# Tree products dealt out anew among two engines in the third loop, and another order of two woven programs in the second loop

## What was changed

Loop 3: the 48 units of a batch get other spots and, at 13 more of them, VectorE multiplies where ScalarE did (17 of 48 instead of 4). Spots before a normalisation's result (`f1_n`, `f1_n2`, `a2_n`, `f2_n`) lose a unit here and there and go to VectorE. Of the units at `f1_lead` ScalarE does two behind its stack instead of ahead of it, of `f1_rt` two behind `f1_w96T`; the unit of `f1_rows` and that of `a2_rows` come behind the copy of the row maxima. Of the five units at `f2_path` ScalarE does two behind the gelu. A new spot, `a2_probs`, has three units between the probabilities of `a2`, and `f2_turned` has two ahead of the batch's last products, in place of `f2_end` behind them. Loop 2: `front` gives the stack 56.5 planned units of time where it had 50, the scores 53 where it had about 74, and stretches what follows by 1.25 where it had 1.05; `back` runs to its own time 40 at a rate of 1.4 and goes on at 110 at a rate of 1.25, where it ran through at 1.28.

```diff
--- before.py
+++ after.py
@@ -863,7 +863,7 @@
                 yield at((5.3, 7.2)[s])
                 high(s)
             if side:
-                side(act, "f1_lead")
+                side(act, "f1_lead", 0, 3)
             for s in range(nt):
                 for n, later in zip(STACK_OF[0], (1.1, 3.2, 5.2)):
                     yield at(FIRST + STEP * s + later)
@@ -878,6 +878,8 @@
                         act.wait_ge(chan(f"{tag}_stack{i}", None).full, len(STACK_OF[i]) * (batch[0] * nt + s + 1))
                     high(s + 2)
             act.drain().then_inc(S(f"{tag}_stacked"), 1)
+            if side:
+                side(act, "f1_lead", 3)
 
         def dve_stack(dve, tag, nt, at):
 
@@ -1007,13 +1009,15 @@
             for i in range(3):
                 sp.dma_start(Q6[96 + i:97 + i, 0:NH * ne, :], MR[NH * ne * i:NH * ne * (i + 1), :]).then_inc(S(f"{tag}_mplaced"), 16)
 
-        def attend_act(act, tag, ne, at):
+        def attend_act(act, tag, ne, at, side=None):
             yield at(MAXIMA + 1)
             M = chan(f"{tag}_mrows", None)
             ps, w = M.get()
             act.wait_ge(M.full, w)
             act.activation(MR[0:3 * NH * ne, :].rearrange("p (c n) -> p c n", c=2), ps[0:3 * NH * ne, :, 0:CH],
                            ACT.Identity).then_inc(S(f"{tag}_mrow"), 1)
+            if side:
+                side(act, "f1_rows")
             SB = chan(f"{tag}_scoreT", None)
             ku = 0
             for e in range(ne):
@@ -1753,9 +1757,9 @@
             dve.drain()
 
         UNITS2 = 8 * T
-        SPOTS = dict(f1_n=2, f1_lead=5, f1_max=4, f1_rows=2, f1_place=2, f1_probs=2, f1_n2=3, f1_rt=5, f1_w96=4,
-                     a2_n=2, a2_parts=6, a2_rows=1, f2_n=3, f2_path=6, f2_end=1)
-        BY_DVE = ("f1_place", "f1_probs")
+        SPOTS = dict(f1_n=2, f1_lead=5, f1_max=4, f1_rows=1, f1_place=2, f1_probs=2, f1_n2=2, f1_rt=7, f1_w96=3,
+                     a2_n=2, a2_parts=5, a2_rows=1, a2_probs=3, f2_n=2, f2_path=5, f2_turned=2)
+        BY_DVE = ("f1_n", "f1_place", "f1_probs", "f1_n2", "a2_n", "a2_probs", "f2_n", "f2_turned")
         assert sum(SPOTS.values()) == UNITS2
 
         def units_of(spot, only=None):
@@ -1807,14 +1811,16 @@
             for k in units_of(spot, only):
                 tree_pe(pe, batch[0] - 1, k)
 
-        def side_act(act, spot):
-            if batch[0] > 0 and spot not in BY_DVE:
-                for k in units_of(spot):
+        def side_act(act, spot, a=0, b=None):
+            assert spot not in BY_DVE
+            if batch[0] > 0:
+                for k in units_of(spot)[a:b]:
                     tree_act(act, batch[0] - 1, k)
 
-        def side_dve(dve, spot):
+        def side_dve(dve, spot, a=0, b=None):
+            assert spot in BY_DVE
             if batch[0] > 0:
-                for k in units_of(spot):
+                for k in units_of(spot)[a:b]:
                     tree_dve(dve, batch[0] - 1, k)
 
         def tree_add_dve(dve, b):
@@ -1912,7 +1918,6 @@
             act.activation(wrq, PS[0:64, 4, 0:128], ACT.Identity)
             act.activation(wrk, PS[0:64, 5, 0:128], ACT.Identity)
             act.drain().then_inc(S("f1_wr"), 1)
-            side_act(act, "f1_n")
             A = chan("f1_proj", None)
             act_empty(act, A, F[0], D, scale=P("f1_ln1"), signal="f1_xT")
 
@@ -1925,22 +1930,22 @@
             straight(act_stack(act, "f1", 2, fill, natural, side_act))
             act_table(act, ACT.Exp)
             side_act(act, "f1_max")
-            side_act(act, "f1_rows")
-            straight(attend_act(act, "f1", 1, natural))
+            straight(attend_act(act, "f1", 1, natural, side_act))
             H = chan("f1_turn", None)
             act_empty(act, H, F[8], D, signal="f1_yT")
             act_norm(act, T, "f1_m")
-            side_act(act, "f1_n2")
             act_empty(act, H, F[0], 128, scale=P("f1_ln2"), signal="f1_x2T")
             act_softmax(act, lg2[:, :, 0:8], "f1_ps")
             act_table(act, ACT.Silu)
-            side_act(act, "f1_rt")
+            side_act(act, "f1_rt", 0, 5)
             act_empty(act, H, F[1], 96, signal="f1_w96T")
+            side_act(act, "f1_rt", 5)
             side_act(act, "f1_w96")
             experts_act(act, "f1e", KT1, ACT.Silu, None)
 
         def ffn1_dve(dve):
             dve_norm_twice(dve, of_batch(h_all), Xs, xn[:, :, :], T, 1e-5, 1e-6, "f1_n").then_inc(S("f1_normed"), 1)
+            side_dve(dve, "f1_n")
             tree_add_dve(dve, batch[0] - 2)
             R = chan("f1_rot", None)
             for s in range(2):
@@ -1984,6 +1989,7 @@
             dve.drain()
             dve.tensor_copy(twice(x2tok), xn[:, :, :].unsqueeze(2).broadcast_to([P0, T, 2, D])).then_inc(S("f1_n2"), 1)
             dve.tensor_tensor(of_batch(h_all), of_batch(h_all), Xs, ALU.add)
+            side_dve(dve, "f1_n2")
             Y = chan("f1_rt", None)
             for b in range(NB):
                 ps, w = Y.get()
@@ -2066,6 +2072,8 @@
                             pe.matmul(ps[0:P0, m, 0:CH], key[:, tcols(j)], q[:, cols(c)], start=(k == 0), stop=False)
                         ins = pe.matmul(ps[0:P0, m, 0:CH], ones3[:, :], MR[0:3, cols(c)], start=False, stop=True)
                     ins.then_inc(SB.full, 1)
+                if u in (1, 3, 6):
+                    side_pe(pe, "a2_probs", only=[u // 2 if u < 6 else 2])
                 if u >= 2:
                     i = u - 2
                     c, p = units[i]
@@ -2087,7 +2095,6 @@
 
         def attn2_act(act):
             act_norm(act, T, "a2", ACT.Exp)
-            side_act(act, "a2_n")
             A = chan("a2_proj", None)
             act_empty(act, A, F[0], D, signal="a2_xT")
             act_empty(act, A, F[1], 128)
@@ -2098,8 +2105,8 @@
             act.activation(KC[0:D, :], F[2][0:D, :], ACT.Identity)
             act.drain().then_inc(S("a2_high"), 1)
             side_act(act, "a2_parts")
+            act_empty(act, A, MR, 3, signal="a2_mrow")
             side_act(act, "a2_rows")
-            act_empty(act, A, MR, 3, signal="a2_mrow")
             SB = chan("a2_scoreT", None)
             for k in range(3 * NC):
                 ps, w = SB.get()
@@ -2112,6 +2119,7 @@
         def attn2_dve(dve):
             dve_norm(dve, of_batch(h_all), Xs, T, D, 1e-5, "a2")
             dve.drain().then_inc(S("a2_normed"), 1)
+            side_dve(dve, "a2_n")
 
             upper, lower = P("minus64", 0, 1), P("minus64", 1, 2)
             rq, rk = F[8], F[9]
@@ -2140,11 +2148,14 @@
                     dve.tensor_tensor(r8[0][:, :], r8[0][:, :], M3[:, :, i], ALU.add)
                     dve.drain()
             dve.drain().then_inc(S("a2_maxima"), 1)
+            side_dve(dve, "a2_probs", 0, 2)
             OC = chan("a2_o", None)
             for c in range(NC):
                 ps, w = OC.get()
                 dve.wait_ge(OC.full, w)
                 dve.tensor_copy(F[3][0:65, cols(c)], ps[0:65, 0:CH]).then_inc(OC.free, 1)
+                if c == 0:
+                    side_dve(dve, "a2_probs", 2)
             dve.drain().then_inc(S("a2_gathered"), 1)
             G = chan("a2_back", None)
             for b in range(NB):
@@ -2174,31 +2185,31 @@
             side_pe(pe, "f2_path", 10.2)
             pe_turn(pe, A, Ag[:, :, 0:128], 128, "f2_weights")
             pe_turn(pe, A, Ag[:, :, 128:256], 128, None)
+            side_pe(pe, "f2_turned")
             pe.wait_ge(S("f2_aT"), past("f2_aT") + 1)
             pe.wait_ge(V.free, V.n_put)
             upper, lower = NODE[batch[0] % 2]
             pe_tokens(pe, chan("f2_b2", singles(0, 2)), [(upper, P("f2_b2", 0, 64)), (lower, P("f2_b2", 64, 128))], D)
-            side_pe(pe, "f2_end")
 
         def ffn2_act(act):
             act_norm(act, T, "f2", ACT.Gelu)
-            side_act(act, "f2_n")
             A = chan("f2_turn", None)
             act_empty(act, A, F[0], D, signal="f2_xT")
-            side_act(act, "f2_path")
+            side_act(act, "f2_path", 0, 3)
             act.wait_ge(S("f2_path"), past("f2_path") + 1)
             act.activation(Lg[:, :, :], Lg[:, :, :], ACT.Abs)
             act.drain()
             act.activation(Lg[:, :, :], Lg[:, :, :], ACT.Gelu).then_inc(S("f2_gelu"), 1)
+            side_act(act, "f2_path", 3)
             upper, lower = NODE[batch[0] % 2]
             act_empty(act, A, upper, 128)
             act_empty(act, A, lower, 128, signal="f2_aT")
-            side_act(act, "f2_end")
 
         def ffn2_dve(dve):
             dve_norm(dve, of_batch(h_all), TREE_X[batch[0] % 2], T, D, 1e-5, "f2").then_inc(S("f2_normed"), 1)
             dve.memset(Ag[:, :, 0:1], 1.0)
             dve.memset(Ag[:, :, 255:256], 0.0)
+            side_dve(dve, "f2_n")
             V = chan("f2_logit", None)
             for t in range(T):
                 ps, w = V.get()
@@ -2218,6 +2229,7 @@
             dve.sem_inc(S("f2_path"), 1)
             dve.wait_ge(S("f2_gelu"), past("f2_gelu") + 1)
```

(5 more changed lines are left out.)

## The program it belongs to

```python
# f2, the tree: node weights a[n] (path times gelu of the node's logit), then
# y = sum over n of a[n] * (x @ w2s[n]) + sum over n of a[n] * b2s[n]
# The kernel computes it as: Z[t, (d, o)] = sum_n a[t, n] * w2s[n, d, o]     (TensorE)
#                            y[t, o]      = sum_d x[t, d] * Z[t, (d, o)]     (product, then sums)
# f0, the attention of loop 2, 4 query experts, 4 heads, causal:
scores = jnp.einsum('bnesd,bntd->bnest', q, k) * d ** 0.5 + causal
att = jax.nn.softmax(scores, axis=-1)
qkv = jnp.einsum('bnest,bntd->bnesd', att, v)
```

## Where the time went without the edit

| | before |
|---|---|
| median of 3 runs | 3240.95 us (3229.89 to 3244.07) |
| profiled execution | 3234.46 us, its span 3232.6 us |
| TensorE busy | 2745.6 us (85%) |
| VectorE busy | 1830.9 us (57%) |
| ScalarE busy | 1385.0 us (43%) |
| GpSimd busy | 605.6 us (19%) |
| one full turn of loop 2, 752 to 983 us | 231 us |
| a batch of loop 3 with tree units, 2080 to 2367 us | 287 us, TensorE 240.22 busy, ScalarE 140.46, VectorE 117.69 |
| the last batch's units behind loop 3, 2367 to 2455 us | 88 us |

### Its profile

One profiled execution on the slowest core, in us unless ns is written; L12 is line 12 of the kernel. 1 busy time (PEld: TensorE's weight loads), 2 busy tenths in 40 slices (PEclk: granted clock), 3 DMA queues, 4 the chain that ended last, 5 costly groups with the idle time before them and its releaser, 6 DMA issues.

```text
span 3232.6 us, 48623 instructions
## 1 busy us (share of the span) xinstructions
PE 2745.6 (85%) x18789; PEld 1707.9 (53%) x18789; DVE 1830.9 (57%) x3221; ACT 1385.0 (43%) x2857; POOL 605.6 (19%) x463
## 2 busy tenths in 40 slices
PE   8988788887887888898888789788889788887978
PEld 5555354554654647676453445345345465564746
DVE  6777564735726814553453443245325958768595
ACT  4445324244253252332554454455413536454453
POOL 3444200000000000000212121122143503324051
PEclk9999777886886898899998788789889999989899
DMA  3000000000000000000000000000000000000000
GB/s 145 6 1 1 1 2 1 1 2 1 1 2 1 1 2 1 30 25 1 1 1 1 1 1 1 0 1 1 1 0 1 1 4 1 1 4 1 4 1 4
DMA packets 11072, 20.40 MB, mean 6 GB/s; under 512 B 9449, under 2 KB 9689, under 8 KB 9945
## 3 DMA queue, kind: packets, MB, share of 16 engines
q1 hardware_dynamic: 10840, 17.29, 1.5%
HBM read 16.17 MB, written 0.76 MB: 5 GB/s over the span
## 4 chain that ended last, share of the span: by engine, by line
PE 48%; DVE 20%; DVEq 8%; issue 7%; ACT 6%; ACTq 2%; POOLq 2%; POOL 1%; PEldq 1%; PEld 1%; DMA 1%; SPq 1%
PE psum L416 7%; DVEq L2438 5%; PE psum L436 4%; PE psum L1776 4%; DVE SCB L2439 4%; PE psum L1777 4%; DVE mx L1042 3%; PE psum L997 3%; PE psum L980 3%; PE psum L455 3%; PE psum L932 2%; ACT sx_all L1790 2%; PE psum L1710 2%; PE psum L843 1%; ACT SCB L1029 1%
## 5 line engine op out<-in xcount | busy, mean ns | idle before, releaser
L416 PE MATMUL psum<-identb 128*128 128x128 bf16 x6065 | 404.4, 234 | 22.6 <-DVEq L2394 14.4
L416 PEld LDWEIGHTS psum<-identb 128*128 128x128 bf16 x6065 | 388.8, 106 | 54.3 <-issue 32.4
L2379 POOL TENSOR_TENSOR SCB<-SCB,FB 128x744 f32<-128x744 f32 x128 | 226.3, 1768 | 487.1 <-DVE SCB L2439 462.5
L1790 ACT ACTIVATE sx_all<-psum,weights 124x64 f32<-124x64 f32 x1056 | 230.1, 329 | 141.9 <-PE psum L1777 139.2
L1042 DVE TENSOR_REDUCE mx<-psum 124x2 f32<-124x248 f32 (+2 forms) x360 | 253.4, 755 | 46.7 <-PE psum L939 23.9
L1835 POOL TENSOR_TENSOR weights<-sx_all 124x512 f32<-124x512 f32 x24 | 32.0, 1332 | 1313.5 <-ACTq L1792 1304.1
L1838 POOL TENSOR_TENSOR weights<-weights,sx_all 124x512 f32<-124x512 f32 x144 | 160.5, 1115 | 558.1 <-ACTq L1792 502.8
L1029 ACT ACTIVATE SCB<-psum 124x744 f32<-124x744 f32 x360 | 216.4, 650 | 108.4 <-PE psum L983 80.0
L932 PE MATMUL psum<-FB 96*124 96x124 bf16 (+2 forms) x720 | 191.2, 344 | 49.1 <-DVE mx L1042 39.2
L2439 DVE TENSOR_TENSOR_SCAN SCB<-SCB,psum 128x743 f32<-128x743 f32 x128 | 217.8, 1701 | 10.1 <-issue 0.9
L1777 PE MATMUL psum<-tree_w,weights 127*124 127x512 f32 x384 | 215.2, 643 | 0.0
(11 more groups left out here) (446 smaller groups left out, 5346.3 us busy)
## 6 DMA issues: line engine op xcount, KB each, us to landing
weights<-pack_dram SPq DMA_DIRECT2D x3, 1497.0 KB, 10.4
tree_w<-selectors_dram SPq DMA_DIRECT2D x1, 2048.0 KB, 9.1
tree_w<-w2s_dram SPq DMA_DIRECT2D x1, 2048.0 KB
tree_w<-w2s_dram SPq DMA_DIRECT2D x1, 2032.0 KB
tree_w<-ups_dram SPq DMA_DIRECT2D x1, 1920.0 KB, 8.9
vtok<-x_dram SPq DMA_DIRECT2D x8, 186.0 KB
tree_w<-selectors_dram SPq DMA_DIRECT2D x1, 960.0 KB, 4.6
weights<-pack_dram SPq DMA_DIRECT2D x1, 790.0 KB, 4.0
```

Source lines behind the costliest of these rows:

```text
L416: pe.matmul(PS[:, bank, 384:512], identb[:, :], identb[:, :], start=True, stop=True)
L1790: ins = act.activation(RING[g % 3][:, d, :], TREE_BANKS[g % 2][0:P0, d * D:(d + 1) * D], ACT.Identity, scale=TREE_X[b % 2][:, t, 8 * m + d ...
L2379: pool.tensor_tensor(RC[k % 2], RS[k % 2], CS[k % 2], ALU.mult).then_inc(S(f"a3{dn}_read"), 1)
```

## Timing with the edit

The kernel now needs 2.3% less time.

The kernel went from 3238.57 us (median of 4 runs, 3229.89 to 3244.07) to 3162.29 us (4 runs, 3156.36 to 3168.52); the ratio is 0.9767, 95% interval 0.9737 to 0.9797. That is 76 us less.

| stretch, us | before | after | difference |
|---|---|---|---|
| loop 2: three full turns | 693.7 | 736.9 | +43.2 |
| end of loop 2 to loop 3's first matmul | 97.0 | 99.8 | +2.8 |
| loop 3, with the last batch's units | 1144.8 | 1043.3 | -101.5 |
| loop 4, whose code is the same | 777.3 | 762.2 | -15.1 |
| everything ahead of loop 2's full turns | 519.8 | 524.5 | +4.7 |

What follows compares the result with a forecast made beforehand. The prediction took loop 3 to be bound by chains through in-order queues, not one engine. Loop 3 was to give 20 us a batch, 60 in all, and loop 2 15 over three turns, making 3166 us, range 3120 to 3215.

Steps and rivals of the forecast that it cites:

- 60 us in loop 3: Loop 3: handing over and moving tree units was to save 20 us a batch, 60 in all.
- 15 us in loop 2: Loop 2: the new plan was to save 5 us a turn, 15 over three turns.
- the four normalisations give 8 us a batch: Loop 3, where ScalarE's units stand ahead of the next PSUM copy: these spots together were to give 8 us a batch.
- with three units ahead of the gelu about 8 us go: Loop 3: VectorE's 13.4 us wait for a gelu behind six ScalarE units was to lose about 8 us a batch.
- units behind the stack and the maxima 5, the last unit 3, three units among `a2`'s probabilities cost 4: Loop 3, per batch: units moved behind stack and row maxima give 5 us, the dropped last unit 3; `a2`'s three return 4.
- a net of 4: Loop 3, per batch: 5 us from moved units and 3 from the dropped last one, less 4 given back between `a2`'s probabilities.
- the turn of loop 2 gains 2 to 14 us; I take 5: Loop 2: scores alone, with TensorE's back work moved beside the probabilities, were to save 2 to 14 us a turn, taken as 5.
- the sum of three stretches: Loop 2, one turn: first stretch unchanged, scores alone some 57 us, probabilities with the back's work beside them 99 to 110.
- The price of the maxima: Loop 2, scores: a turn's 72 maxima at 0.754 us each were to take VectorE 54 us.

## Afterwards

### Why the prediction was right in its total and wrong in its parts

The prediction was 3166 us (3120 to 3215) and the kernel took 3162.29. It made the gain out of 60 us in loop 3 and 15 us in loop 2. In the profiles loop 3 gave 101.5 us, loop 2 took 43.2 us, and loop 4, whose code is the same, gave 15.1. The misses cancel, so that the total came out is luck.

**The main cause of the gain** is that ScalarE's units no longer stand ahead of the PSUM copies that follow the four normalisations; it carries 38 to 45 of the 101.5 us in loop 3, the largest part that was tried by itself. At the start of `f2` ScalarE copied the transposed tokens 6.1 us after VectorE had normalised them, because three units came first, and 0.6 us after it in the new kernel. With nothing but the ten units a batch at the four normalisations given to VectorE, the old kernel took 3194.09 us (ratio 0.9856, 0.9822 to 0.9890), 47 us less; with eight such units given back to ScalarE in the new one it took 3225.74 us, 63 us more, of which 45.1 stand in loop 3. In the first of these two kernels loop 3 took 38.0 us less than before, which gives the other bound.

**Step: "the four normalisations give 8 us a batch".** Right in kind, and mis-sized: a batch of loop 3 became 13.7 us shorter when VectorE got these units in the old kernel (534.1 us for two batches, 561.5 before) and 17.2 longer when ScalarE got them back in the new one (528.3 us, 493.9 without). Two errors of size lie in it. A unit was priced as the sum of its eight instructions, 8 x 0.329 = 2.6 us, but they overlap: the timeline shows 1.74 us for the eight, and units in a row start 1.9 us apart. That overstated ScalarE's share. In the other direction, only waits were priced, and not the shorter matmuls that came with their end: with the whole change the 2024 matmuls of two batches took 437.49 us instead of 476.24, at a granted clock of 0.93 instead of 0.86. Of the 67.6 us that two batches lost, 38.8 are this and 28.9 idle time. The Trainium skill, "ScalarE: Activation LUTs", section "What ACT_TABLE_LOAD costs", says that ACTIVATEs in a row overlap by about 93 ns; the trace agrees in kind and shows more, (8 x 329 - 1740) / 7 = 127 ns.

**Step: "with three units ahead of the gelu about 8 us go".** Right in kind, and mis-sized for the same price of a unit: VectorE's wait fell from 13.4 to 7.7 us, by 5.7. Most of such a wait reaches the end of the batch. With all five units put ahead of the gelu again it rose by 3.9 us, and two batches took 500.4 us instead of 493.9, 3.2 us each, where four kernels with the same loop 3 lie within 0.5 us of one another. By that share the 5.7 us are worth some 4.7 us a batch, an estimate.

**Step: "units behind the stack and the maxima 5, the last unit 3, three units among `a2`'s probabilities cost 4".** Not tried one by one. A batch lost 33.8 us; with the 13.7 to 17.2 us of the normalisations and the estimate of 4.7 for the gelu taken off, 12 to 15 us lie in these moves and in the other units handed over, where the prediction had a net of 4, and they stay undivided.

**Step: "the turn of loop 2 gains 2 to 14 us; I take 5".** Wrong in sign: a turn went from 231.2 to 243.2 us, and without the new plan the kernel took 3124.21 us (ratio to before 0.9660, against 0.9767 for the whole change), some 35 us less than with it. The step that failed is the sum of three stretches, the first 61 us left as it was, then 57 for scores alone and 99 to 110 for the probabilities with the back beside them. From the first maximum to the first matmul of the probabilities the turn takes 61.2 us instead of 97.3, so the scores alone were nearly as fast as said; the probabilities take 110.8 us, just past the upper edge. (The price of the maxima was read from rows of loop 3, but it holds: a turn has 72 too, at 755 ns.) But the first stretch had been cut at a time that lay 7 us ahead of the first maximum: to that mark it is 68.1 us before, and 71.2 after. With these marks the change saves 36 us beside the scores, and pays 45 beside the probabilities and 3 in the stack. In the probabilities TensorE was busy for 96% of the 65.8 us before, and of the 45 us 36 are matmul time and 9 idle. Beside the scores TensorE had a fifth of its time free; taking the work away there saved 25 us of matmul time and 12 of idle. Over the turn TensorE's idle time stays (40.6 and 42.5 us), and the same 1492 matmuls take 10 us more at a lower granted clock (0.79 and 0.75).

How far that lower clock is a cause and how far a trace is only in part known. In the probabilities it fell from 0.95 to 0.82. Dummy matmuls ahead of them raised it to 0.87, and the stretch was 3.0 us shorter; but they held back its first matmul by 5.4 us, and that kernel took 3178.61 us. So the half clock on entry is worth about 3 of the 45 us; the low clock later in the stretch was not tried. The pause of the back is about half of the loss: without it, and with all else new, loop 2 took 716.7 us (736.9 with it, 693.7 before). In that kernel the scores, which the new plan still runs faster, end ahead of the back, and 9 us saved beside them cost 13 beside the probabilities. The whole time stayed at 3162.39 us: in that profile loop 4, whose code is the same, took 17 us more.

**What stays open.** Loop 4's 15 us are no part of the argument, and no run shows why they came. Over eight profiles of kernels with the same code there it took 761 to 766 us (three, the new kernel among them) or 774 to 782 (five, the kernel before among them), at a granted clock of 0.96 or 0.97 in the shorter ones and 0.93 to 0.95 in the longer. Effects below some 20 us are therefore read here from the loop in question in the profile, not from the whole time; each such reading rests on one profile of a kernel.

### What to carry to other kernels

Side work put into a queue "where the engine waits" must be read from the queue that runs it: an engine may idle and still have the next copy on the path, and the side work belongs on the one whose next instruction nobody waits for. When two programs are woven, price a stage by the engine that is full in it: work moved beside a stage with TensorE 96% busy cost more there than it had saved elsewhere, though VectorE idled. Cut a trace at the first instruction of each stage before adding up stretches. Judge a small move by the stretch that repeats the same from kernel to kernel, as two batches of loop 3 did within 0.5 us, and not by a sum that varies by more than the effect. And look at the parts when the total comes out right.

### What the runs showed of the hardware

The weaving also changes ScalarE's table loads. The groups of one turn, before and then after, show the automatic loads ahead of the probabilities' Exp and of the copies: 10 loads of 1.283 us a turn in all where there were 7, since functions of the back now come between the exponentials.

```profile
L443 ACT ACT_TABLE_LOAD x1 | 1.3, 1283 | 0.1
L1029 ACT ACT_TABLE_LOAD x1 | 1.3, 1283 | 0.0
```

```profile
L1033 ACT ACT_TABLE_LOAD x4 | 5.1, 1283 | 0.2 <-issue 0.2
...
L443 ACT ACT_TABLE_LOAD x2 | 2.6, 1283 | 0.0
```

Not expected either was how much of a gain in waits comes as clock. In loop 3 the 2024 matmuls of two batches took 476, 460, 457 and 437 us at granted clocks of 0.86, 0.88, 0.90 and 0.93 (before; the normalisations alone handed over; the whole change with eight units given back; the whole change). The product of the two stays within 405 to 411 us, so the matmuls' time follows the clock; that the clock rose because the waits shrank is what the four kernels suggest, and no run shows it by itself.
